# Attention of the feed-forward block in units of one image: row tiles for scores, weights normalised before their transposes, contexts on column tiles

### What does this kernel compute?

```python
B, S, _ = x.shape                      # 64, 65, 128
dh = D // NH                           # 16
q = (x @ Wq + bq).reshape(B, S, NH, dh)
k = (x @ Wk + bk).reshape(B, S, NH, dh)
v = (x @ Wv + bv).reshape(B, S, NH, dh)
scores = jnp.einsum('bqhd,bkhd->bhqk', q, k) / jnp.sqrt(dh)
attn = jax.nn.softmax(scores, axis=-1)
ctx = jnp.einsum('bhqk,bkhd->bqhd', attn, v).reshape(B, S, D)
sa = ctx @ Wo + bo
x = _layernorm(x + sa, g1, beta1)      # then gate, experts, layernorm
```

### What was edited?

The unit becomes one image, every second slot. k is written by ScalarE in four copies, each scaled by a 0/1 column (`head_rows`) that keeps head r and head r+4; scores are two matmuls on 64 rows each, into two banks of `ps_h`. VectorE takes maxima and differences over eight heads, then the sums of the exponentials and their reciprocals; GpSimd multiplies the weights by them. The normalised weights are transposed into the same two banks, copied by ScalarE, and multiplied with v as the stationary operand: two heads of 16 columns, one of them zeros, per column tile of 32, added over r. The context comes out transposed, and ScalarE copies it to `cxT`. The division, `km`, `cx` and the transposes of `cx` are gone. The ranks for the experts go to `ps_a1`, in slot 5 instead of 3, and are read in slot 6 instead of 4; the ring of residual rows has three places instead of four.

```diff
-        kT = sb("kT", [D, 2, R])
-        va = sb("va", [S, 2, GI, H * VW])
-        km = sb("km", [D, 2, UH, S])
+        kT = sb("kT", [D, 2, HR, R])
+        va = sb("va", [S, 2, GI * 4, 2 * HT, DH2])
-        ps_s = ps("ps_s")
-        ps_e = ps("ps_e")
+        ps_h = ps("ps_h", 1024)
...
# GpSimd
-            def masked_k(g, u, p):
...
-                nc.gpsimd.tensor_tensor(km[:, u % 2, :, :], kv, mv, ALU.mult).then_inc(s_km, 1)
+            def attention_weights(g, b):
+                e = e2[:, b % 2, :, :].rearrange("p a n -> p (a n)").rearrange("p (h n) -> p h n", h=H)
+                upto(pool, s_er, GI, g, b + 1)
+                nc.gpsimd.tensor_tensor(e, e, sm2[:, b % 2, :].unsqueeze(2).broadcast_to([S, H, S]), ALU.mult).then_inc(s_en, 1)
...
-                masks(6, 7)
+                if F2:
+                    attention_weights(f2, 2)
                 if A1:
                     weights(g1, 0)
+                    weights(g1, 1)
+                if F2:
+                    attention_weights(f2, 3)
...
# TensorE
+            def scores(g, b, pq):
+                if b == 0:
+                    upto(pe, s_q, 1, g)
+                    upto(pe, s_k, HR, g)
+                upto(pe, s_s2, GI, g, b)
+                upto(pe, s_eT, GI, g, b - 1)
+                upto(pe, s_cT, GI, g, b - 1)
+                cols = slice(b * S, (b + 1) * S)
+                for t in range(2):
+                    rows = slice(64 * t, 64 * t + 64)
+                    mm = nc.tensor.matmul(ps_h[0:S, t * 512:t * 512 + SW].rearrange("p (r n) -> p r n", r=HR), qT[rows, pq, cols],
+                                          kT[rows, pq, :, cols], start=True, stop=True)
+                mm.then_inc(s_s2p, 1)
+            def weight_transposes(g, b):
+                upto(pe, s_en, GI, g, b + 1)
+                upto(pe, s_cT, GI, g, b)
+                upto(pe, s_s2, GI, g, b + 2 if b < GI - 1 or g < G - 1 else GI)
+                for h in range(H):
+                    c0 = (h // 4) * 512 + (h % 4) * S
+                    mm = nc.tensor.transpose(ps_h[0:S, c0:c0 + S], e2[:, b % 2, h // 4, (h % 4) * S:(h % 4 + 1) * S], ident[0:S, 0:S])
+                mm.then_inc(s_eTp, 1)
+            def contexts(g, b, pq):
+                upto(pe, s_eT, GI, g, b + 1)
...
+                for r in range(HT):
+                    for t in range(4):
+                        h = HT * t + r
+                        mm = nc.tensor.matmul(ps_h[32 * t:32 * t + 32, CX0:CX0 + S],
+                                              va[:, pq, b * 4 + t, 2 * r:2 * r + 2, :].rearrange("p r n -> p (r n)"),
+                                              eT[:, h // 4, (h % 4) * S:(h % 4 + 1) * S], start=(r == 0), stop=(r == HT - 1))
+                mm.then_inc(s_cp, 1)
...
-                    gc_, uc, pc, C_ = (f3, 7, p, F3) if slot == 0 else (f2, slot - 1, 1 - p, F2)
-                        scores(f2, slot, 1 - p)
+                    gc_, bc, pc, C_ = (f3, GI - 1, p, F3) if slot < 2 else (f2, slot // 2 - 1, 1 - p, F2)
+                    if F2 and slot % 2 == 0:
+                        scores(f2, slot // 2, 1 - p)
...
-                    if C_:
-                        exp_transposes(gc_, uc)
+                    if C_ and slot % 2 == 0:
+                        weight_transposes(gc_, bc)
...
-                                mm = nc.tensor.transpose(ps_f[:, b * S:(b + 1) * S], cx[:, p, b, :], ident[0:S, 0:S])
...
-                    if C_:
-                        contexts(gc_, uc, pc)
-                    if F4 and slot == 3:
+                    if C_ and slot % 2 == 1:
+                        contexts(gc_, bc, pc)
+                    if F4 and slot == 5:
                         upto(pe, s_oh, 1, f4)
...
# ScalarE
+                        copy(cxT[:, bc * S:(bc + 1) * S], ps_h[:, CX0:CX0 + S], s_cT)
...
+                        copy(eT[:, :, :], ps_h[0:S, :].rearrange("p (a n) -> p a n", a=2)[:, :, 0:SW], s_eT)
...
-                            copy(kT[:, p, :], ps_f[:, 0:R], s_k)
+                            for r in range(HR):
+                                nc.scalar.activation(kT[:, p, r, :], ps_f[:, 0:R], ACT.Copy, scale=head_rows[:, r:r + 1]).then_inc(s_k, 1)
...
# VectorE
+                    if F2 and slot % 2 == 0:
...
+                        v.tensor_reduce(mv, sv, AX, ALU.max).then_inc(s_s2m, 1)
...
+                        v.tensor_tensor(e2[:, b % 2, :, :].rearrange("p a (h n) -> p a h n", n=S), sv,
+                                        mv.unsqueeze(3).broadcast_to([S, 2, H // 2, S]), ALU.subtract).then_inc(s_s2, 1)
+                    if F2 and slot % 2 == 1:
...
+                        v.tensor_reduce(sm2[:, b % 2, :].rearrange("p (a h) -> p a h", a=2),
+                                        e2[:, b % 2, :, :].rearrange("p a (h n) -> p a h n", n=S), AX, ALU.add).then_inc(s_es, 1)
...
+                        v.reciprocal(sm2[:, b % 2, :], sm2[:, b % 2, :]).then_inc(s_er, 1)
...
-                        v.reciprocal(rcx[:, uc % 2, :].unsqueeze(2), cv[:, :, DH2:VW]).then_inc(s_cr, 1)
...
-                        v.tensor_tensor(cx[:, p if slot == 0 else 1 - p, b, hf * UH * DH2:(hf + 1) * UH * DH2].rearrange("p (h n) -> p h n", h=UH),
...
```

More of the change, by code:

```diff
@@ L58, in vit_tower_kernel @@
     EPS = 1e-5
[L59 to L62, removed]
+    HT = H // 4
+    HR = H // 2
+    SW = (H // 2) * S
+    CX0 = SW
     T_SLOT = [2, 2, 2, 3, 3, 3, 3, 3]
@@ L67, in vit_tower_kernel @@
     X_AT = {0: ((0, 1, 1),), 2: ((0, 2, 0),), 3: ((0, 2, 1),), 4: ((1, 0, 0),), 5: ((1, 0, 1),), 7: ((1, 1, 0),)}
-    RANK0 = 300
-    XR = 4
+    XR = 3
     assert sum(T_SLOT) == STEPS and G % 2 == 0 and G >= 10
@@ L154, in vit_tower_kernel @@
         qT = sb("qT", [D, 2, R])
-        kT = sb("kT", [D, 2, R])
-        va = sb("va", [S, 2, GI, H * VW])
-        km = sb("km", [D, 2, UH, S])
[L158 to L162, removed]
+        kT = sb("kT", [D, 2, HR, R])
+        va = sb("va", [S, 2, GI * 4, 2 * HT, DH2])
+        e2 = sb("e2", [S, 2, 2, SW])
+        eT = sb("eT", [S, 2, SW])
+        mx2 = sb("mx2", [S, 2, H])
+        sm2 = sb("sm2", [S, 2, H])
+        head_rows = sb("head_rows", [D, HR])
         cxT = sb("cxT", [D, R])
@@ L186, in vit_tower_kernel @@
         ps_f = ps("ps_f")
-        ps_s = ps("ps_s")
-        ps_e = ps("ps_e")
+        ps_h = ps("ps_h", 1024)
+        ps_s, ps_e = ps_h[:, 0:512], ps_h[:, 512:1024]
         s_ld = [sem(f"weights_loaded{k}") for k in range(8)]
@@ L202, in vit_tower_kernel @@
         s_wv2 = sem("wv_blocks_zeroed")
+        s_oe = sem("head_rows_ready")
         s_ldv = sem("wv_blocks_loaded")
@@ L267, in vit_tower_kernel @@
         s_e2 = sem("scores_exp")
[L268 to L273, removed]
+        s_es = sem("exp_sums")
+        s_er = sem("exp_sum_recips")
+        s_en = sem("attention_weights")
+        s_eTp = sem("attention_weights_T_psum")
+        s_eT = sem("attention_weights_T")
+        s_cp = sem("context_T_psum")
         s_cT = sem("context_T")
@@ L320, in vit_tower_kernel @@
         zb = osb[:, 6:8, :].rearrange("p a n -> p (a n)").rearrange("p (a n) -> p a n", a=NR)
[L321 removed]
+        xtT = kT[:, :, 0, 0:128]
         w1c = oxT[:, :, :].rearrange("p a n -> p (a n)")[:, 0:2 * W1C].rearrange("p (a n) -> p a n", a=2)
@@ L431, in vit_tower_kernel @@
         wk_nat = x_ring[0:DH, 0, DH:2 * DH]
-        wv2 = kT[:, 0, 0:2 * DH]
-        wout_raw = km[:, :, :, :].rearrange("p a h n -> p (a h n)")[:, 0:4 * D]
+        wv2 = kT[:, 0, 0, 0:2 * DH]
+        wout_raw = kT[:, 1, :, :].rearrange("p r n -> p (r n)")[:, 0:4 * D]
         wsl_nat = x_ring[0:M, 1, 0:DH]
@@ L813, in body @@
                 A1, F1, F2, F3, F4 = (on(i, k) for k in (1, 4, 5, 6, 7))
[L815 to L822, removed]
                 if F1:
@@ L829, in body @@
                                             ALU.add).then_inc(s_xr, 1)
-                masks(2, 3)
                 if A1:
                     rstd("a1", s_a1c, s_a1r, g1)
-                masks(4)
+                if F2:
+                    attention_weights(f2, 0)
+                    attention_weights(f2, 1)
                 if F3:
                     rstd("f3", s_f3c, s_f3r, f3)
-                masks(5)
-                if F3:
                     upto(pool, s_tn, 1, f3)
@@ L949, in body @@
                 for slot in range(8):
-                    gc_, uc, pc, C_ = (f3, 7, p, F3) if slot == 0 else (f2, slot - 1, 1 - p, F2)
-                    if F2:
-                        if slot == 5 and F4:
-                            upto(pe, s_base, 1, f4)
-                        scores(f2, slot, 1 - p)
+                    gc_, bc, pc, C_ = (f3, GI - 1, p, F3) if slot < 2 else (f2, slot // 2 - 1, 1 - p, F2)
+                    if F2 and slot % 2 == 0:
+                        scores(f2, slot // 2, 1 - p)
                     if slot == 1 and A2:
@@ L963, in body @@
                     if slot == 3 and F3:
-                        upto(pe, s_cT, 1, f3)
```

(95 more changed lines are left out.)

39 lines of the change are left out of this document (3 added, 36 removed).

### What did one profiled run look like?

The page is one execution under the profiler, slowest core; times in us unless marked ns, Lnnn a source line. Parts: engine busy times, 40 slices in busy tenths (PEclk is TensorE's granted clock), DMA queues, the critical chain, the costliest instruction groups (busy, mean ns, idle before and its releaser), DMA issues.

```text
span 1015.9 us, 19986 instructions
## 1 busy us (share of the span) xinstructions
PE 878.4 (86%) x6474; PEld 748.1 (74%) x6475; DVE 668.8 (66%) x2334; ACT 502.8 (49%) x1059; POOL 408.2 (40%) x495
## 2 busy tenths in 40 slices
PE   2489888999999999999999999999898888478881
PEld 1377777878887888878788887878787766468770
DVE  7255565595969687786969687775745555446662
ACT  1235455565565555565565556443343232068770
POOL 7011011132334435352524434252433444448995
PEclk9679899999999998999999999997675765579996
DMA  8675244133140404133140400000000140024434
GB/s 183 156 172 121 47 95 101 39 64 78 25 99 10 107 2 106 34 75 66 42 96 12 106 2 12 1 13 1 12 1 11 46 158 5 15 60 54 54 47 102
DMA packets 75762, 61.66 MB, mean 61 GB/s; under 512 B 8120, under 2 KB 72348, under 8 KB 75484
## 3 DMA queue, kind: packets, MB, share of 16 engines
q1 hardware_dynamic: 64684, 54.58, 23.1%
q0 software_dynamic: 7808, 4.83, 3.7%
q10 hardware_dynamic: 3184, 1.14, 0.6%
HBM read 51.45 MB, written 11.75 MB: 62 GB/s over the span
## 4 chain that ended last, share of the span: by engine, by line
PE 44%; issue 17%; POOL 16%; DVE 16%; SPq 3%; ACT 2%; DMA 1%; POOLq 0%; DVEq 0%; ACTq 0%
PE ps_t L898 8%; PE ps_a L942 4%; POOL rows_by_expert L856 4%; PE ps_e L929 4%; PE ps_s L909 3%; DVE x_ring L1402 3%; POOL rs_m L531 3%; PE ps_a L1056 3%; PE ps_a L1038 3%; PE ps_a L973 3%; POOL km L809 2%; POOL rs_f L801 2%; PE ps_e L918 2%; PE ps_f L966 2%; POOL h_rows L526 2%
## 5 line engine op out<-in xcount | busy, mean ns | idle before, releaser
L898 PE MATMUL ps_t<-xd,w_tok 124*128 124x256 f32 x672 | 210.0, 434 | 19.5 <-DVE xd L1575 19.5
L898 PEld LDWEIGHTS ps_t<-xd,w_tok 124*128 124x128 f32 x672 | 126.7, 203 | 44.3 <-issue 20.2
L1189 ACT ACTIVATE eT<-ps_e 65x260 f32<-65x260 f32 x128 | 49.1, 383 | 186.7 <-PE ps_e L918 185.1
L1189 ACT ACTIVATE xd<-arena 28x896 f32<-28x896 f32 x96 | 106.5, 1115 | 30.2 <-DMA arena<-in_x 28.4
L1530 DVE RECIPROCAL rcx<-ps_e 65x4 f32<-65x4 f32 x128 | 22.4, 175 | 140.9 <-PE ps_e L929 140.2
L809 POOL TENSOR_TENSOR km<-kT,head_mask 128x260 f32<-128x260 f32 x128 | 79.6, 631 | 81.7 <-PE ps_s L909 81.4
L801 POOL TENSOR_TENSOR rs_f<-ve_f,mhalf 65x4 f32<-65x4 f32 x32 | 38.5, 1203 | 172.5 <-DVE ve_f L1392 172.5
L918 PEld LDWEIGHTS ps_e<-ident,e 65*65 65x65 f32 x512 | 54.9, 160 | 59.8 <-issue 51.0
L929 PE MATMUL ps_e<-va,eT 65*65 65x17 f32 x1024 | 90.2, 223 | 7.8 <-ACT eT L1189 7.6
L909 PE MATMUL ps_s<-km,qT 128*65 128x260 f32 x256 | 94.7, 456 | 2.4 <-POOL km L809 1.3
L929 PEld LDWEIGHTS ps_e<-va,eT 65*65 65x65 f32 x1024 | 83.0, 157 | 16.2 <-ACT eT L1189 11.8
(11 more groups left out here) (244 smaller groups left out, 1989.1 us busy)
## 6 DMA issues: line engine op xcount, KB each, us to landing
arena<-in_x SPq DMA_DIRECT2D x192, 196.0 KB
osb<-rows_by_expert SPq DMA_DIRECT2D x40, 66.0 KB, 1.9
h_rows<-h SPq DMA_DIRECT2D x16, 130.0 KB
out<-h_rows SPq DMA_DIRECT2D x1, 2080.0 KB, 8.3
arena<-in_L_ffn_W SPq DMA_DIRECT2D x1, 2048.0 KB, 8.4
arena<-in_L_tok_W SPq DMA_DIRECT2D x1, 1176.0 KB, 5.7
h_rows<-hT_all SPq DMA_DIRECT2D x2, 512.0 KB
rows_by_expert<-ts,pos_i POOLq DMA_INDIRECT x64, 2.2
```

The costliest lines, as they stand in the source:

```text
L898: mm = nc.tensor.matmul(ps_t[:, 0:GI * NPP], w_tok[0:KP, s, :], xd[0:KP, :, s, :], start=(s == 0), stop=(s == STEPS - 1))
L1189: nc.scalar.activation(dst, src, ACT.Copy).then_inc(s, 1)
```

### How fast was the old version?

| | |
|---|---|
| median of three runs | 1012.65 us (1010.28 to 1020.99) |
| profiled execution, its own time | 1017.64 us |
| its span | 1015.9 us |
| PE busy | 878.4 us, 86% |
| PEld busy | 748.1 us, 74% |
| DVE busy | 668.8 us, 66% |
| ACT busy | 502.8 us, 49% |
| POOL busy | 408.2 us, 40% |
| granted TensorE clock, mean | 0.873 of full speed |

### What was expected?

The prediction took TensorE to bound the steady stretch (307 of 320 us busy). About 5.1 us added less 2.9 saved gave 2.2 a round, 35 us over sixteen, less some slack: about 1040 us, range 985 to 1080.

### Did it help?

Run time went up by 21.7%.

The changed kernel takes 1234.12 us (median of four runs, 1228.84 to 1238.11) against 1014.81 us before: a ratio of 1.217, 95% interval 1.211 to 1.223. It is slower by 22%, far above the range given.

What follows compares the result with a forecast made beforehand.

Steps and rivals of the forecast that it cites:

- Slower: Whole kernel: the predicted direction, about 1040 us; slower by over 1% was given a chance of 0.60.
- the 2.2 predicted: Full rounds: the net loss in us a round, about 5.1 added less about 2.9 saved.
- Matmuls at the rate of before: TensorE in full rounds: passes priced from the earlier profile, scores at 0.22 us and contexts at 0.054 us each.
- Stalls of 4.6 us a round, all on VectorE: Transposes in slots 0, 2 and 6 wait 1.2 us each, 3.6 a round; 1 us more for VectorE late twice.
- GpSimd's work is alike, nothing counted: GpSimd in attention: its work stays about the same, so no time was added for it.
- 2.9 us a round saved, 1.3 of them for tiles, half of what a partial overlap would give: TensorE in attention: context transposes 0.25 us, wait on the divided context 1.3, tile overlap 1.3; about 2.9 a round.
- the 2.6 that were halved: Scores and contexts under partial tile overlap: 0.9 and 1.7 us a round saved, of which half, 1.3, was counted.
- the old wait of 1.3 us: TensorE's wait on the divided context, 9.4 us over seven rounds, 1.3 a round, expected to go.
- ScalarE's four copies of k, 0.5 us: Four scaled copies of k in place of one delay ScalarE by 1.1 us, half of it exposed.
- The other side, about 980 us, if the tiles overlap fully and VectorE is never late: Stalls stay at 3.6 us, 2 us a round come off; faster by over 1% was given 0.27.
- The 5.7 us in this step: Saving if four contexts and both scores run at once, with the context transposes and the divided-context wait gone.

### Why was the prediction wrong?

The main cause of the 22%: the new order of attention makes TensorE wait for other engines 7.5 us a round, up to 2.4 us at a time, against 1.7 us before, and its clock falls to 1.2 GHz in or just after those waits and stays there for over 60% of the round, busy or not. Of 18.7 us more a round, the waits are 5.7 and the clock about 16, less some 3 us of matmul work saved. The tiles aren't the cause. With nothing changed in the kernel before, which has no tiles, but a wait of the scores for a small ScalarE copy, added in three of the eight slots, it went from 1010 to 1021 us up to 1172 us, at a clock of 0.74 and not 0.97. And the changed kernel, with tiles and work as they are and only ScalarE's copy of the context, the transposes of the weights and GpSimd's sending of rows moved in their engines' orders, took 1007 us at a clock of 0.94, 0.991 of before.

- *Slower.* The prediction said slower, because scores and transposes share banks, so that TensorE must wait for VectorE. The direction was right, the range (985 to 1080 us) was not. Without the clock the net would have come near, but by luck: 5.7 us more of waiting less 3.3 us of work saved are 2.4 us a round, against the 2.2 predicted, with a wait left out, another sized too long and a saving sized too small.
- *Matmuls at the rate of before.* This step failed most. The sum added stalls at their own length and priced all other work from rows at a granted clock of 0.97. The runs put about 16 of the 18.7 us a round on the clock. The rows of before had shown only waits under a microsecond, and nothing in the sum asked what longer ones do. The Trainium skill (TensorE: Matmul & The Clock Gate, HAM oscillation) describes a kernel that waits between blocks of matmuls, loses the clock in each wait and starts each block slow. The trace agrees: 1.00 at 616 us, 0.60 in the window with no matmul at 617.5 us, 0.50 after it. The waits that the Trainium skill tells of there are for transfers and last some 3 to 5 us; here three waits a round, of 1.0, 2.4 and 2.0 us, were enough.
- *Stalls of 4.6 us a round, all on VectorE.* This step named the smaller of the two waits, and sized it too long. The transposes waited 1.8 us a round for VectorE, 0.5 to 0.7 us at a time and not 1.2, since the matmuls between scores and transposes, most of them at the lower clock, lasted 1.0 to 1.2 us and not 0.5; in slot 4, as predicted, they didn't wait. The scores waited 5.4 us a round for ScalarE's copy of the context, which the sum left out: 0.23 us long, but behind 1.11 us of pixel copies and others in ScalarE's program order. The two waits hide each other. With the copy moved ahead of the pixel copies, the wait for VectorE grew to 3.9 us in slot 0 and the kernel took 1157 us; with the transposes moved later alone, 1133 us; with both, 1039 us.
- *GpSimd's work is alike, nothing counted.* The sum of its work was; its order wasn't. The last image's weights and the later ranks pushed the sending of rows onto the next round's deviations, 3.1 to 3.4 us a round once the other waits were gone. With the sending moved as well, 1039 us became 1007 us.
- *2.9 us a round saved, 1.3 of them for tiles, half of what a partial overlap would give.* The tiles were sized too small. At full clock an image's contexts took 0.37 us and its scores 0.61 us, against two times 0.43 and two times 0.44 before: 3.0 us over four images, above even the 2.6 that were halved. With the transposes of the context, which are gone (0.25 us), that is 3.3 us; the old wait of 1.3 us is gone too.
- *ScalarE's four copies of k, 0.5 us.* They hardly reached TensorE: it waited 0.7 us in 220 us for what comes behind them in ScalarE's order.
- *The other side, about 980 us, if the tiles overlap fully and VectorE is never late.* The tiles overlap in part. With the context's copy, the transposes and the sending of rows moved, the kernel came to 1007 us. The 5.7 us in this step are 5.9 by its own terms, which changes little.

### What carries over to other kernels?

Price a new wait on a nearly full TensorE by what it does to the granted clock: here 3.5 us more of waiting a round, added to the kernel before with nothing else changed, cost 15.4 us. Before a change of order, follow each new handoff through the program order of the engine that serves it, and look at what stands ahead of the short copy (here 1.11 us of pixel copies and more), not at its length (0.23 us). When one wait is taken off, look at the next one before judging a theory by the time: three stood one behind the other here.

### What was not expected of the hardware?

The clock doesn't come back as soon as TensorE is busy again: after it fell in the gap at 617.5 us it stayed at 1.2 GHz until 648.5 us, the last 8 us of it with every window full. Nor does each wait act alike. Of the three waits of that round for the context's copy, the one of 1.0 us (from 605.7 us) was over for 0.9 us when the clock fell, for 7 us; in the one of 2.4 us it fell after 0.5 us, for 31 us; in the one of 2.0 us (from 653.4 us) at its end, for 3 us. The rounds beside it repeat this. That the waits bring the clock down is shown by adding them to the kernel before and by taking them off the changed one; what sets the moment of each fall and its length is open, since no run varied the work around the waits by itself.

The tiles overlap in part. These are contexts and scores at a granted clock of 1.00, from the chain of waits of the changed kernel with the context copied early on ScalarE:

```profile
607.99 0.37 PE ps_h L925 x16
...
610.21 0.61 PE ps_h L903 x4
```

Sixteen passes on four column tiles took 23 ns each, where eight passes of the former contexts took 0.43 us, 54 ns each. The operands changed places as well: a pass now moves 65 columns against 32 loaded, where it moved 17 against 65. But as an estimate, 65 columns at the rate of the former scores (0.22 us for 260) would take 55 ns a pass, so 23 ns means that passes run side by side. Four passes of 260 columns on two row tiles took 0.15 us each, where two of the former scores took 0.44 us, 0.22 each. The Trainium skill (TensorEngine Tiling (Array Packing), Tiling Modes) says that different tiles load weights and multiply in parallel; the trace agrees for whole passes, at about 2.3 times for four column tiles and 1.4 times for two row tiles.
